# A Mamba-2 block with routed gates: the output projection of the chunk in front placed behind the diagonal product

## What was changed

In every chunk, `out_proj(n - 1)` moves from the end of TensorE's chunk n to the place between the diagonal product of chunk n and the transposes of x of chunk n + 1. Its wait for the copy of B is now for that of chunk n (count n + 1), where it was for that of chunk n + 1 (count n + 2). The output projection of the last chunk, behind the loop, stays where it is. The other engines are not changed.

```diff
@@ -1346,6 +1346,9 @@
                         last = mm(bank[4][64 * (h % 2):64 * (h % 2) + 64, (h // 2) * P:(h // 2 + 1) * P], Xdt[:, c % 2, h * HD:(h + 1) * HD],
                                   Em[:, c % 2, h, :], start=False, stop=(h >= H - 2), skip_group_check=True)
                     last.then_inc(yd_done, 1)
+                    if not first_chunk(first, c):
+                        pe.wait_ge(B_evac, n + 1)
+                        out_proj(n - 1, (c - 1) % CPS)
                     bb, cc, ss = (b, c + 1, s) if c < CPS - 1 else (1 - b, 0, s + 1)
                     if c < CPS - 1 or more:
                         x_by_token(n + 1, bb, cc, ss, False)
@@ -1381,10 +1384,6 @@
                         x_in(s + 1, 1 - b, 2 * c + 2, False)
                     if c == CPS - 1 and more2:
                         x_in(s + 2, b, 0, False)
-                    if not first_chunk(first, c):
-                        if c < CPS - 1 or more:
-                            pe.wait_ge(B_evac, n + 2)
-                        out_proj(n - 1, (c - 1) % CPS)
```

## The computation

```python
xn = _layernorm(x, axis=-1)
# _forward(xn, ...):
zxbcdt = norm(xn) @ in_proj_w.T            # z, xBC, dt
xBC = silu(causal_conv4(xBC) + conv_b)     # xs, B, C
a_c = dt * A, in chunks; X = xs * dt
Y_diag = einsum('bcln,bcsn,bhcls,bcshp->bclhp', Cc, Bc, Lmat, Xc)
states = einsum('bcln,bhcl,bclhp->bchpn', Bc, decay_states, Xc)
Y_off = einsum('bcln,bchpn,bhcl->bclhp', Cc, prev, exp(a_cum))
y = Y_diag + Y_off + D * xs
y = y * silu(z)
y = y * rsqrt(mean(y * y, -1) + EPS) * rms_w
s = xn + y @ out_proj_w.T                  # the output projection
g = silu(tile_routed_linear(xn))           # one of 8 weights per token
out = x + s * g
```

## Baseline

| | |
|---|---|
| median of 3 runs | 927.4 us (924.09 to 928.34) |
| profiled execution, its own time | 927.33 us |
| span of the profile | 925.6 us |
| TensorE matmul busy | 748.0 us (81%) |
| VectorE busy | 679.0 us (73%) |
| ScalarE busy | 586.9 us (63%) |
| GpSimd busy | 442.5 us (48%) |
| output projection, matmuls | 512 of 383 ns each, 122.7 us busy |

### One profiled run, no edit

How to read it: one execution, slowest core, us unless ns; L and a number is a source line. 1 busy time by engine, 2 the same in 40 slices (tenths; PEclk the granted TensorE clock), 3 DMA queues, 4 the chain that set the end, 5 groups by cost and what they waited for, 6 DMA issues and landing times.

```text
span 925.6 us, 17387 instructions
## 1 busy us (share of the span) xinstructions
PE 748.0 (81%) x4993; PEld 517.3 (56%) x4995; DVE 679.0 (73%) x1255; ACT 586.9 (63%) x1124; POOL 442.5 (48%) x525
## 2 busy tenths in 40 slices
PE   5555304755589889999999999999999999999984
PEld 4455302223467656666666666666666566666663
DVE  2799785663333268898888988889889898897863
ACT  3588500433455656768778687686876967768752
POOL 5233147772000056545565455564554646545564
PEclk9999997877699999999999999999999999999997
DMA  6399546755477640522414315144042350432310
GB/s 206 118 349 347 242 165 217 280 175 158 141 218 222 191 112 24 135 64 81 128 36 114 80 59 128 47 104 112 27 128 62 89 122 17 133 68 78 106 36 23
DMA packets 82196, 119.00 MB, mean 129 GB/s; under 512 B 13068, under 2 KB 61084, under 8 KB 82076
## 3 DMA queue, kind: packets, MB, share of 16 engines
q1 hardware_dynamic: 74000, 98.54, 35.4%
q0 software_dynamic: 6144, 16.79, 5.7%
q10 hardware_dynamic: 2020, 3.28, 1.3%
HBM read 65.45 MB, written 44.70 MB: 119 GB/s over the span
## 4 chain that ended last, share of the span: by engine, by line
PE 51%; ACT 16%; issue 14%; POOL 9%; DMA 5%; DVE 4%; SPq 1%; ACTq 0%; POOLq 0%; DVEq 0%
PE bank L1325 9%; PE bank L1209 8%; PE bank L1204 7%; PE bank L1346 5%; POOL sorted_scratch L433 4%; ACT Em L660 3%; PE bank L1261 3%; PE bank L1339 3%; ACT xc L607 3%; PE bank L1250 3%; PE bankL L1250 2%; POOL rs L418 2%; PE bank L1361 2%; DMA sorted_scratch<-sx,idx 2%; DMA idx<-pos_all 2%
## 5 line engine op out<-in xcount | busy, mean ns | idle before, releaser
L962 DVE SCALAR_TENSOR_TENSOR xc<-bank,conv_w_scaled,xc 128x511 f32<-128x511 f32 (+2 forms) x288 | 213.6, 743 | 35.4 <-ACT xc L596 31.5
L1204 PE MATMUL bank<-xT,w_in 128*128 128x512 f16 x576 | 144.3, 389 | 23.9 <-DVE xc L962 12.8
L495 POOL TENSOR_TENSOR y<-y,sz 128x512 f32<-128x512 f32 x48 | 61.1, 1273 | 167.7 <-DVE y L1074 167.7
L1325 PE MATMUL bank<-w_out,y 128*128 128x256 f32 x512 | 122.7, 383 | 7.7 <-DVE BT L1006 7.2
L1325 PEld LDWEIGHTS bank<-w_out,y 128*128 128x128 f32 x512 | 96.9, 191 | 27.1 <-DVE BT L1006 8.5
L664 ACT ACTIVATE xsT<-bank 128x512 f32<-128x512 f32 x64 | 38.0, 593 | 111.1 <-PE bank L1261 111.0
L596 ACT ACTIVATE xc<-bank,conv_bias_all,conv_w_scaled 128x512 f32<-128x512 f32 x96 | 74.3, 775 | 52.4 <-PE bank L1204 52.0
L1204 PEld LDWEIGHTS bank<-xT,w_in 128*128 128x128 f16 x576 | 56.8, 100 | 90.2 <-issue 21.9
L1209 PE MATMUL bank<-xT,w_in 128*128 128x512 f16 x360 | 87.6, 379 | 3.0 <-DVE S L1091 1.8
L1001 DVE SCALAR_TENSOR_TENSOR Em<-Em,bank 128x1024 f32<-128x1024 f32 x64 | 77.5, 1211 | 16.4 <-PE bank L1289 13.3
L433 POOL DMA_INDIRECT sorted_scratch<-sx,idx x64 | 69.8, 1091 | 35.8 <-issue 18.0
(11 more groups left out here) (217 smaller groups left out, 1618.6 us busy)
## 6 DMA issues: line engine op xcount, KB each, us to landing
ea_by_channel<-ea_scratch SPq DMA_DIRECT2D x32, 512.0 KB, 7.6
sorted_scratch<-zrow SPq DMA_DIRECT2D x18, 512.0 KB, 4.3
ffn_x<-sorted_scratch SPq DMA_DIRECT2D x72, 128.0 KB, 2.6
gate_scratch<-ffn_gate SPq DMA_DIRECT2D x72, 128.0 KB, 2.4
xg<-in_L_attn_x SPq DMA_DIRECT2D x16, 512.0 KB, 5.1
xT_scratch<-xTs SPq DMA_DIRECT2D x16, 512.0 KB, 2.9
sx<-xn_all SPq DMA_DIRECT2D x16, 512.0 KB, 3.2
xin<-in_L_attn_x SPq DMA_DIRECT2D x16, 512.0 KB, 3.5
```

Source lines behind the costliest of these rows:

```text
L962: nc.vector.scalar_tensor_tensor(xc[:, b, u, tap:], bank[u % 2][:, 0:SEQ - tap], cws[:, u, TAPS - 1 - tap:TAPS - tap], xc[:, b, u, tap:], ...
L1204: last = mm(bank[u % 2][:, :], wz[:, w, k, DI + u * P:DI + (u + 1) * P], xT[:, b, a, k, :], start=(i == 0), stop=(i == 3 * KT - 1))
L1325: last = mm(bank[3][:, 2 * P:], y[:, c, k, :], wo[:, k, :], start=(k == 0), stop=(k == ZT - 1))
```

## Measured

The kernel now needs 2.5% more time.

The changed kernel takes 950.2 us (948.87 to 951.02), the kernel before 927.87 us on the same chip: a ratio of 1.0246, with a 95% interval of 1.0227 to 1.0266. It is slower by 2.5%.

What follows compares the result with a forecast made beforehand. TensorE was taken to bound the kernel over most of the span. 927.4 us plus 11 for waits in 14 full sequences, minus 4 for the first and last, gave 934.4 us; 8 times in 10 between 922 and 943.

Steps and rivals of the forecast that it cites:

- the projection would wait for VectorE's eviction: Behind the diagonal product: the projection needs its bank freed at 676.70, while the diagonal product ends near 676.33.
- A wait of 0.35 us: TensorE's wait ahead of the moved projection until VectorE frees the bank, some 0.35 us, with the transposes that much later.
- Two such waits in a sequence: Two TensorE waits of some 0.35 us for the bank, together an estimated 0.5 us a sequence, the second partly absorbed.
- a third one: At the last chunk of a sequence, VectorE frees the bank only at 687.37; projection and transposes end another 0.3 us later.
- the sum of 0.8 us a sequence, 11 us in all: Bank waits of 0.5 us plus 0.3 us at the last chunk, times 14 full sequences: 11 us lost.
- a loss of 0.3 us: Last chunk: despite TensorE's wait for the SiLU until 689.41, projection and transposes end at 689.70, 0.3 us later.
- The first and the last sequence: Without the next sequence's projections, state product hides behind the mask, bank about 0.7 us late; 0.6 us won in six chunks, 4 us.
- The strongest counter-argument: VectorE runs ahead and frees the bank in time; only the end gain stays, near 921 us; faster by over 0.5%: 0.2.

## Afterwards

### Why the prediction was wrong

The prediction was 934 us with a range of 922 to 943; the kernel takes 950.2 us. The direction held, the size did not: 7 us were forecast and 22.3 measured.

The main cause of the outcome is a closed loop between TensorE and VectorE over one half of a PSUM bank. In its new place the projection must wait until VectorE has evicted the projection in front of it. VectorE does that last, behind the column sums of its chunk. Its work there waits for the transposes of x, and TensorE now issues these behind the projection. With the eviction placed ahead of the column sums, and nothing else altered, the 14 sequences with convolution work fell from 552.0 to 532.8 us, against 529.4 in the kernel before, and the kernel from 950.2 to 935.3 us; with the old order kept in the last sequence it was 931.1 us. An extra copy of 0.42 us a chunk on VectorE, added to the changed kernel ahead of the eviction and so inside the loop, cost 19.3 us; the same copy ahead of x times dt, where VectorE stood idle, took 0.74 us a chunk and cost 1.5 us.

A second cost stands beside it, a wait for the eviction of z at the state product of chunk 3, which swallowed what the new place wins in chunk 3.

Point by point:

- That the projection would wait for VectorE's eviction was right. A wait of 0.35 us was expected; in odd sequences the trace shows 0.33 us behind the diagonal product of chunk 1 and 0.44 us behind that of chunk 2. Behind that of chunk 3 it is 0.54 us.
- The step that failed is the size of these waits: "Two such waits in a sequence give an estimated 0.5 us, since the second is partly absorbed by the first", and with a third one the sum of 0.8 us a sequence, 11 us in all. It moved TensorE later and left VectorE's times where they were. But a later transpose makes VectorE's chunk later, and with it the next release, so nothing is absorbed: from projection to projection it takes the length of the loop, 10.39 us in the trace, where TensorE took 10.0 us. With the eviction placed early these waits fell from some 23 to under 2 us in the 14 sequences, and 19.2 us came back: that is what they cost, where 11 were forecast. In all a sequence lost 1.6 us, over 14 sequences 22.7 us.
- Half of the sequences lose more: in even ones the wait behind chunk 1 is 0.87 us. In chunk 0 of these, ScalarE's table load of 1.28 us stands between the copy of the transposes and the exponential, and it reaches VectorE's convolution through ScalarE's later work (VectorE waited 0.93 us there). The kernel before has the same table load and the same 0.93 us in its even sequences, and they took no longer than its odd ones. The prediction did not look at it. That it is the cause of the longer even sequences is read from the traces and not tested.
- A wait was put at nothing: without the projection ahead of it, the state product of chunk 3 waits 0.78 us for the eviction of z, 10.9 us in all. Against the kernel before it cost little, since the new place wins about as much in chunk 3: there the projection fills TensorE's waits for the SiLU of x, B and C, 11.9 and 4.1 us before and nothing after. With the eviction placed early, and this wait still there, the stretch from the diagonal product of chunk 2 to the next sequence takes 17.5 us, as in the kernel before. With the projection of chunk 2 put back to its old place, which covers the eviction of z, the stretch takes 16.4 us, and that kernel takes 924.35 us, 0.3% less than the kernel before, though the loop in its chunks 0 and 1 is still there. At the last chunk the prediction counted a loss of 0.3 us; from its diagonal product to the next it takes 0.8 us less.
- The first and the last sequence were expected to win 4 us, 0.6 us in each of six chunks. They won nothing that shows in the total: outside of the 14 sequences the changed kernel's profile is 0.9 us longer. The last sequence's diagonal products came 1.0 us closer together (0.6, 0.3 and 0.1 us), but from the last diagonal product to the end it took 18.8 us instead of 17.4. The first sequence took 31.3 us to the start of the next, 29.9 before; in the four other profiled kernels with every projection in the new place it ranges from 28.3 to 31.2, so one profile can't tell a win from a loss there.
- The strongest counter-argument, that VectorE would run ahead because it no longer waits for the projection, was wrong for the same reason as the size. VectorE has less to wait for there (its evictions waited 31.4 us for the projection before and 3.5 after), but it waits for the transposes instead, 69.4 us where it was 23.8.

The Trainium skill bears on this in the page Perfetto Trace Analysis, section Optimizing Tensor Performance: independent groups of matmuls should rotate through different PSUM banks, so that the eviction of one overlaps the matmuls of the next. The trace agrees as far as it goes: the projection has one half bank for all chunks, and its wait for the eviction grew from 0.6 to 28.1 us once it stood where nothing else covered the eviction. No run here gives it a second buffer.

### What to carry to other kernels

When an instruction moves ahead on one engine, write down everything that it waits for in the new place, and follow each back on its own engine: if that chain leads to something that now stands behind the moved instruction, it is a loop, and the period is its length, however idle each engine looks. A delay in a loop is not to be computed with the other engine's old times. And two cheap tests tell such a loop from a full engine: release the buffer a step earlier in the other engine's order, and put the same extra work once inside the loop and once outside. Count too what the moved instruction stood in front of in its old place: here it had covered the eviction of z, and putting back that one projection in four was worth 25.9 us against the changed kernel (950.2 to 924.35), the projection's own waits in chunks 2 and 3 among them.

### What was not expected of the hardware

Two kernels were the changed one with a spare copy of 512 columns a chunk added on VectorE. The copy had a median of 416 ns (409 to 430) ahead of the eviction of the projection, but one of 544 ns and up to 1076 ns ahead of x times dt. There GpSimd is often at work, as on y times the gate here, from the timeline of the second kernel:

```profile
524.29 1.27 POOL L496 TENSOR_TENSOR y<-y,sz 128x512 f32<-128x512 f32 x1 [4.08 <-DVE y L1075]
524.79 1.06 DVE L1085 CAST spare<-w_out 128x512 bf16<-128x512 f32 x1
```

GpSimd's instruction ends at 525.56 and the copy, which started at 524.79, at 525.85, 0.29 us later. The Trainium skill states in the page SBUF — State Buffer, section Summary: rules for kernel authors, that with VectorE in its two-port mode the second of the two engines to issue blocks until the first is done. The trace agrees in the main: all 41 copies that began with an instruction of GpSimd some 0.5 us under way ended 0.27 to 0.29 us behind it. That is less than the 0.42 us of a copy by itself, so not all of the copy stood still, or GpSimd's ends are off. One copy that began 0.03 us behind an instruction of GpSimd took its 0.42 us. Which mode the copy was in, the trace does not say.

ScalarE's table load of 1.28 us stands ahead of the copy of the transposes in odd sequences and behind it in even ones, in the kernel before as in the changed one. The changed kernel's sequences took 38.9 and 39.9 us by turns, where the kernel before took 37.9 us in both. That the load makes this difference is not tested.
